# A selective scan block: the first normalisation of three chunks made by ScalarE instead of VectorE

### What does this kernel compute?

```python
h = layernorm(x) * norm_w + norm_b
xp, z = split(h @ in_proj_w.T)
u = silu(causal_conv(xp) + conv_b)
dt, B, C = split(u @ x_proj_w.T)
dt = softplus(dt @ dt_proj_w.T + dt_proj_b)
for t in tokens:                                  # per channel d and state n
    state = exp(dt[t, d] * A[d, n]) * state + dt[t, d] * u[t, d] * B[t, n]
    y[t, d] = sum_n(state * C[t, n])
attn = ((y + u * D) * silu(z)) @ out_proj_w.T + x
x1 = layernorm(x + attn)                          # the normalisation of the change
mixed = k[0] * x1[t - 1] + k[1] * x1[t] + k[2] * x1[t + 1]   # per group of tokens
path = argmax(tanh(mixed @ Wo1 + bo1) @ Wo2 + bo2)
f = (mixed @ W1[path] + b1[path]) @ W2[path] + b2[path]
out = layernorm(x1 + layernorm(x1 + f) * gamma + beta)
```

### Which lines change?

For chunks 0 to 2 VectorE no longer writes x1. It makes one small instruction, nb1 = -mean * inverse root, and ScalarE writes x1 from the bank of the projection, one activation (Identity, with a scale and a bias for each row) for each tile of tokens: one for chunk 0, two for chunk 1, and two and a four-row one for chunk 2. ScalarE's new job stands at half step 7; x1's transpose goes from half step 4 to 6, its copy from 6 to 8, the mixing from 6 to 8, and x1b from 7 to 8; the copy of the mixed tokens stays at 9. Chunks 3 and 4 are as they were.

```diff
-PAST = dict(X1B=7, GATE0=-5, GATE1=2, OUT0=2, OUT=2, STAT1=5, ROOT1=5, NORM1=6, X1T=4, MIX=6, HB=11, HA=13,
+PAST = dict(X1B=8, GATE0=-5, GATE1=2, OUT0=2, OUT=2, STAT1=5, ROOT1=5, NORM1=6, ACT1=7, X1T=6, MIX=8, HB=11, HA=13,
             HA_ACT=14, SCORES=13, CHOOSE=14, CHOICE=15, CHOICE8=16, KEEP=17, DVE_KEEP=18, SECOND0=20, SECOND=20,
-            STAT2=24, ROOT2=25, NORM2=26, ROOT3=37, NORM3=39, OUT3=38, X1T_ACT=6, MIX_ACT=9)
+            STAT2=24, ROOT2=25, NORM2=26, ROOT3=37, NORM3=39, OUT3=38, X1T_ACT=8, MIX_ACT=9)
...
+        nb1 = sb("nb1", [P, TILES])
...
+        nb1_ready = sem("nb1_ready")
...
+            def norm1(c):
+                act.wait_ge(nb1_ready, c + 1)
+                src = bank_of("out", c)[:, :].rearrange("p (i m) -> p i m", m=DM)
+                for i, (t, rows, dst) in enumerate(out_rows(c)):
+                    last = activate(dst, src[0:rows, i, :], ACT.Identity, scale=rs[1][0:rows, 0, t:t + 1],
+                                    bias=nb1[0:rows, t:t + 1])
+                last.then_inc(free_sem("out", c), 1)
+
...
+                    if c < NC - 2 and q == past(c, "ACT1"):
+                        norm1(c)
                     if q == past(c, "X1T_ACT"):
                         copy_x1t(c)
...
+            def negative_means1(c):
+
+                a, b = OUT_ALL[c]
+                root_ready(1, OUT_ALL[c])
+                stt(nb1[:, a:b], mv[1][:, a:b, 0], -1.0, rs[1][:, 0, a:b], ALU.mult, ALU.mult).then_inc(nb1_ready, 1)
+
...
                     if q == past(c, "NORM1"):
-                        norm1(c)
+                        if c < NC - 2:
+                            negative_means1(c)
+                        else:
+                            norm1(c)
```

### What did one profiled run look like?

One profiled execution on the slowest core, in us unless ns is written; L12 is line 12 of the kernel. 1 busy time (PEld: TensorE's weight loads), 2 busy tenths in 40 slices (PEclk: granted clock), 3 DMA queues, 4 the chain that ended last, 5 costly groups with the idle time before them and its releaser, 6 DMA issues.

```text
span 178.8 us, 2627 instructions; the slowest of 8 cores (174.5 to 178.8 us)
## 1 busy us (share of the span) xinstructions
PE 137.3 (77%) x784; PEld 82.0 (46%) x784; DVE 132.5 (74%) x237; ACT 130.3 (73%) x296; POOL 124.1 (69%) x101
## 2 busy tenths in 40 slices
PE   6799974979746399859199828997596998899750
PEld 2145862548433138436056513663181585548530
DVE  5176289595557999856999884999988889955433
ACT  3515797985998768798598999366968559846932
POOL 0308623689659889999999999999998938501000
PEclk9999999656996756996759995699858699958985
DMA  4700748389949792029894002366000001000110
GB/s 43 235 8 4 176 76 223 119 184 216 224 107 226 183 228 52 0 66 157 201 231 95 0 5 39 87 104 131 14 0 0 4 0 29 2 4 1 43 31 15
DMA packets 10000, 15.91 MB, mean 89 GB/s; under 512 B 2561, under 2 KB 7297, under 8 KB 9986
## 3 DMA queue, kind: packets, MB, share of 16 engines
q1 hardware_dynamic: 9986, 15.75, 38.9%
HBM read 13.15 MB, written 2.59 MB: 88 GB/s over the span
## 4 chain that ended last, share of the span: by engine, by line
POOL 46%; issue 25%; PE 9%; DMA 6%; DVE 5%; ACT 5%; SPq 1%; POOLq 0%; DVEq 0%
POOL yc L1090 27%; POOL st L1069 14%; DMA head<-in_head 3%; POOL duv L1101 3%; DMA bc_rep<-bc_rows 2%; POOL w1m L1144 1%; POOL x1b L1150 1%; DVE st L1204 1%; PE dec L725 1%; DVE st L1232 1%; PE by_bank L564 1%; DVE hn L1172 1%; PE by_bank L725 1%; DMA bc_rows<-xd 1%; PE bank L512 1%
## 5 line engine op out<-in xcount | busy, mean ns | idle before, releaser
L1232 DVE TENSOR_TENSOR_SCAN st<-dec,st 128x996 f32<-128x996 f32 (+2 forms) x40 | 73.8, 1859 | 12.0 <-ACT dec L896 11.8
L1090 POOL TENSOR_TENSOR yc<-st,bc_rep 128x992 f32<-128x992 f32 (+2 forms) x39 | 69.7, 1797 | 15.2 <-DVE st L1232 15.2
L896 ACT ACTIVATE dec<-dt_rep,head 128x248 f32<-128x248 f32 (+2 forms) x156 | 59.1, 421 | 10.3 <-DVE st L1232 10.2
L1069 POOL TENSOR_TENSOR st<-du_rep,bc_rep 128x992 f32<-128x992 f32 (+2 forms) x18 | 35.5, 1974 | 0.0
L596 PE MATMUL by_bank<-yc,mid 128*32 128x248 f32 (+2 forms) x320 | 26.4, 417 | 6.5 <-POOL yc L1090 6.5
L1215 DVE TENSOR_TENSOR st<-du_rep,by_bank 128x992 f32<-128x992 f32 (+2 forms) x18 | 18.1, 1004 | 2.5 <-DMA du_rep<-du_rows 2.1
L596 PEld LDWEIGHTS by_bank<-yc,mid 128*32 128x32 f32 x320 | 7.7, 120 | 18.5 <-POOL yc L1090 10.4
L502 PE MATMUL bank<-ht,wcx 128*128 128x248 f32 (+1 forms) x64 | 16.1, 415 | 0.0
L502 PEld LDWEIGHTS bank<-ht,wcx 128*128 128x128 f32 x64 | 13.2, 230 | 3.3 <-issue 1.6
L905 ACT ACTIVATE rs<-mv,eps 128x2 f32<-128x2 f32 (+2 forms) x14 | 4.1, 293 | 10.6 <-DVE mv L1165 5.5
L623 PE MATMUL bank<-head,x 128*128 128x128 f32 x8 | 2.3, 352 | 8.6 <-DVE x L1260 8.3
(11 more groups left out here) (172 smaller groups left out, 238.5 us busy)
## 6 DMA issues: line engine op xcount, KB each, us to landing
dt_rep<-dt_rows SPq DMA_DIRECT2D x24, 124.0 KB, 3.9
du_rep<-du_rows SPq DMA_DIRECT2D x24, 124.0 KB, 4.1
bc_rep<-bc_rows SPq DMA_DIRECT2D x12, 186.0 KB, 4.6
tail<-in_tail SPq DMA_DIRECT2D x1, 800.0 KB, 5.4
dt_rows<-dtv SPq DMA_DIRECT2D x6, 124.0 KB, 2.6
du_rows<-duv SPq DMA_DIRECT2D x6, 124.0 KB, 2.3
bc_rep<-bc_rows SPq DMA_DIRECT2D x4, 156.0 KB, 3.6
dt_rep<-dt_rows SPq DMA_DIRECT2D x8, 62.0 KB, 2.3
```

What stands on the lines that cost most here:

```text
L896: last = activate(cols[:, j, 1:], times[:, j, :], ACT.Exp, scale=a_cols[:, J * k + j, n:n + 1])
L1069: tt(segments(s)[:, :, 1:], replicas(du_rep, c)[:, :, k, :], bc_of(c)[:, 0, n, :].unsqueeze(1).broadcast_to([P, J, CH[c]]), ALU.mult).then ...
L1090: tt(products_of(s), segments(s)[:, :, 1:], bc_of(c)[:, 1, n, :].unsqueeze(1).broadcast_to([P, J, CH[c]]), ALU.mult).then_inc(cmul_done, 1)
L1232: nc.vector.tensor_tensor_scan(states, dec[s % 2][:, 0:size], states, 0.0, ALU.mult, ALU.add).then_inc(scan_done, 1)
```

### How fast was the old version?

| what | value |
|---|---|
| time, median of 3 runs | 180.55 us (180.46 to 181.0) |
| the profiled execution's own time | 180.62 us |
| its span, slowest core (core 5) | 178.8 us |
| spans of the eight cores | 174.5 to 178.8 us |
| TensorE busy | 137.3 us (77%) |
| VectorE busy | 132.5 us (74%) |
| ScalarE busy | 130.3 us (73%) |
| GpSimd busy | 124.1 us (69%) |
| VectorE scans, 40 | 73.8 us, mean 1859 ns |
| GpSimd products with C, 39 | 69.7 us, mean 1797 ns |
| ScalarE decays, 156 | 59.1 us, mean 421 ns |
| chain that ended last, by engine | GpSimd 46%, issue 25%, TensorE 9%, DMA 6%, VectorE 5%, ScalarE 5% |

### What was predicted before the run?

GpSimd was taken to bound the kernel between 58 and 142 us; 180.55 us less 0.25 us behind chunk 0, with nothing counted behind chunks 1 and 2, gave 180.3 us, range 179.4 to 181.3 us.

### Faster or slower?

Slower: a run takes 2.3% more time than it did.

The changed kernel takes 185.06 us (183.63 to 185.59, 4 runs) against 180.57 us before (180.46 to 181.0, 4 runs): a ratio of 1.0234, 95% interval 1.0189 to 1.028. It is slower by about 4.5 us, clear of the noise, and outside the range of 179.4 to 181.3 us; the interval leaves open whether the loss is above 2%. Every ratio here leaves out executions in which the cores of one die ran longer than those of the other; the traced execution of the run with the later places alone is one of these, and for it core 6, on the other die, is shown. The profiled execution took 185.59 us, with a span of 183.8 us on its slowest core (core 3).

A forecast was written before the change was run, and what follows sets the result against it.

The forecast's parts named there:

- the price of that instruction: VectorE, chunks 0 to 2: three small instructions of about 0.16 us each, 0.5 us in all.
- 1.9 us saved: VectorE: six instructions of about 0.40 us (2.4 us) give way to three of about 0.16 (0.5 us), mostly off the path.
- What bounds the kernel: Between 58 and 142 us GpSimd bounds the kernel, busy 81.94 of 84.00 us; freeing another engine pays only where GpSimd waits.
- The gain behind chunk 0: Saving of states at 63.10 us, after 1.33 us of GpSimd idleness: scan and rest of the program about 0.25 us earlier.
- ScalarE's activations: ScalarE, chunks 0 to 2: six activations of about 0.28 us, 1.7 us in all, mostly off the path.
- The risk that was named: Behind chunk 1, later mixing delays scan and choice, GpSimd runs dry once: about 181.3 us; slower had chance 0.24.

### Why was the prediction wrong?

**The cause.** The loss of 4.5 us (185.06 us against 180.57 us) comes from one small instruction of VectorE, nb1 = -mean * inverse root, which reads two tiles of SBUF while GpSimd's products with C run (SBUF and PSUM are the two on-chip memories that the kernel's tiles lie in). VectorE's next scan and ScalarE's x1 stand behind it, and GpSimd, which bounds the kernel, then waits for both. In the changed kernel the instruction took 0.40 to 2.97 us and ended, on all eight cores and behind all three chunks, 0.01 to 0.03 us behind GpSimd's last product. Made from a single tensor input in the same place, it took 0.21 to 0.46 us for a chunk, and the changed kernel took 179.92 us, no slower than before (ratio 0.9985, 0.9951 to 1.0018). Added alone to the kernel before, with two SBUF inputs, it cost 3.7% (186.71 us); with one of the two inputs taken from PSUM it took 0.14 to 0.16 us and the kernel 180.24 us (1.003, 1.0003 to 1.0057).

The Trainium skill states in "SBUF — State Buffer", section "Who interferes with whom", that a VectorE instruction with two SBUF inputs contends with a GpSimd instruction that reads SBUF. The trace agrees: beside GpSimd's products it took up to 3.66 us with both inputs in SBUF against 0.14 us with one.

**The step that failed** is the price of that instruction. The prediction took 0.16 us for each of the three, the duration of the same operation at 169.35 us. That row was taken behind the last chunk's products, when GpSimd had no work left; the new instruction stands in GpSimd's busiest stretch, where it is busy for 81.94 of 84.00 us. What should have been read from the row is not its time alone, but what the other engines did beside it. "1.9 us saved" on VectorE became, on the slowest core's trace, 1.29 + 1.90 + 0.93 = 4.12 us for three instructions, against the 2.4 us that the six normalising ones were priced at (2.2 us in the trace of the kernel before).

**What bounds the kernel** was read correctly: GpSimd, between 58 and 142 us. The prediction used it to limit a gain, but the same reading says what a loss costs: GpSimd had 2.06 us of idleness there, so anything that delays the scans or x1 at the chunk borders by a microsecond or two reaches it. Its idleness rose to 6.94 us, and that rise of 4.9 us matches the difference of the two profiled executions (4.97 us).

**The gain behind chunk 0** (the scan 0.25 us earlier, ahead of the saving of states) turned round: the wait there grew from 1.33 to 2.22 us, since the new instruction took 1.29 us in place of 0.40 us. With the instruction made from a single tensor input and the change otherwise as it is, that wait was 1.11 us on the slowest core, about 0.2 us below 1.33, so this step of the sum holds once the price does. The kernel's time then, 0.9985 of the one before (0.9951 to 1.0018), doesn't show so small a gain; with the old places as well it took 178.86 us, 0.9964 (0.9933 to 0.9995).

**ScalarE's activations** were priced at 0.28 us from a plain copy of the same tile; they took 0.44 to 0.46 us in the trace, 2.7 us for six rather than 1.7 us. That lay off the path, as forecast: with all six in place the kernel was no slower once the small instruction was free.

**The risk that was named**, that the later mixing delays the choice of the path and GpSimd runs dry once, came true in part, but it isn't what the loss comes from. ScalarE's copy of the mixed tokens waited 0.86 us behind chunk 1, where 1 to 1.5 us had been forecast. On the slowest core VectorE waited 3.33 us for the scores of the paths (0.74 us before), and GpSimd then 0.72 us for the scan behind the choice. In the 8 us ahead of the scores TensorE was granted 0.60 of its full clock there, against 0.88 before, and the same sixteen matmuls took 3.78 us against 2.05 us. This goes away with the held instruction: with all the new places kept and a single tensor input, the wait for the scores was 0.75 us and the kernel took 179.92 us. And putting the places back with the instruction held left it at 186.02 us.

The later places alone, with VectorE still normalising, took 183.25 us (1.0161, 1.0096 to 1.0226), so the risk is real in that setting, and larger than the 181.3 us given for it. In the traces this price goes with TensorE's clock: there all eight cores waited 2.05 to 2.42 us for the scores, at a granted clock of 0.69 (core 6), while with ScalarE normalising, the same places and the single input all eight waited 0.75 us, at 0.90 (core 4). What kept the clock low in one and not in the other, and whether it is the whole price, isn't shown.

### What carries over to other kernels?

Price an instruction by a row taken beside the same neighbours, not by its fastest row: of a VectorE instruction ask how many of its tensor inputs lie in SBUF, and whether GpSimd works at that moment. Where GpSimd is nearly always busy, as here, give VectorE one tensor input and a scalar for each row, or one input in PSUM: even an instruction of three elements in a row was held for up to 3.66 us. And when the bound is an engine with 2 us of slack in 84, look for what a change can add to the waits ahead of it before counting what it frees.

### What did the runs show of the hardware?

A held VectorE instruction was not let in between two GpSimd instructions that follow each other without a gap. GpSimd's products of 2.1 us run in pairs of 4.2 us. In the changed kernel, in the kernel before with the small instruction added, and in the changed kernel with the places put back, all 72 of the small instructions with two SBUF inputs ended 0.01 to 0.03 us behind the end of the pair; those that started during the first product were held through the second, for up to 3.66 us. The length of the hold followed the GpSimd work that was left: the same instruction of three elements in a row took from 0.40 to 3.66 us.

A single-input multiplication with a scalar for each row was not held in any of 48 cases beside GpSimd's products (0.20 to 0.46 us for one to three of them), although that scalar lies in SBUF too. Nor were VectorE's scans, which read one input from PSUM (the decays) and one from SBUF (the states): in the changed kernel a scan took 2.22 us at 62.01, while GpSimd stood idle, and 2.22 us at 65.23, beside GpSimd's products.
